# Softmax denominators: a logarithm and an exponential in two steps, and four heads inverted by VectorE

**Profiler page.** The page is one execution under the profiler, slowest core; times in us unless marked ns, Lnnn a source line. Parts: engine busy times, 40 slices in busy tenths (PEclk is TensorE's granted clock), DMA queues, the critical chain, the costliest instruction groups (busy, mean ns, idle before and its releaser), DMA issues.

```text
span 1866.4 us, 28715 instructions; the slowest of 8 cores (1854.8 to 1866.4 us)
## 1 busy us (share of the span) xinstructions
PE 1777.6 (95%) x9188; PEld 872.8 (47%) x9188; DVE 1195.4 (64%) x1801; ACT 1043.7 (56%) x1202; POOL 577.6 (31%) x774
## 2 busy tenths in 40 slices
PE   4899999999989999999999999999999999999995
PEld 2345666666534444444444444444444444444442
DVE  5686787888747775555555555555556756575786
ACT  3452788888872236666666666666665323232335
POOL 1010233333340004444444444444445100000075
PEclk9899999999999999999999999999999999999997
DMA  9883323334187745555555555554448576675829
GB/s 204 198 194 57 58 46 69 69 69 69 46 137 197 187 94 109 114 113 108 105 107 110 113 100 103 106 112 83 87 90 136 113 148 123 121 150 108 193 39 225
DMA packets 135794, 215.16 MB, mean 115 GB/s; under 512 B 78145, under 2 KB 96961, under 8 KB 129761
## 3 DMA queue, kind: packets, MB, share of 16 engines
q0 software_dynamic: 33024, 125.91, 39.7%
q1 hardware_dynamic: 102626, 87.42, 17.4%
HBM read 287.23 MB, written 29.36 MB: 170 GB/s over the span
## 4 chain that ended last, share of the span: by engine, by line
PE 85%; DMA 6%; ACT 3%; issue 3%; DVE 2%; POOL 0%; DVEq 0%; ACTq 0%; SPq 0%; POOLq 0%
PE ps L996 40%; PE ps L1028 17%; PE ps L914 6%; PE ps L874 6%; PE ps L894 5%; PE ps L831 4%; PE ps L783 3%; ACT slab L1198 2%; PE ps L770 2%; DMA slab<-xb 1%; DMA slab<-hscr 1%; DMA slab<-out 1%; DMA slab<-wk_p 1%; DMA slab<-wv_p 1%; DMA out<-slab 1%
## 5 line engine op out<-in xcount | busy, mean ns | idle before, releaser
L996 PE MATMUL ps<-slab 128*128 128x512 bf16 x3472 | 749.9, 379 | 1.6 <-ACT slab L1253 1.6
L996 PEld LDWEIGHTS ps<-slab 128*128 128x128 bf16 x3472 | 339.6, 98 | 411.8 <-issue 2.6
L1028 PE MATMUL ps<-slab 128*128 128x512 bf16 x1792 | 389.4, 380 | 6.6 <-DVE slab L1740 2.7
L1253 ACT COPY slab<-ps 128x512 f32<-128x512 f32 x310 | 181.4, 585 | 256.3 <-PE ps L996 255.2
L1198 ACT ACTIVATE slab<-ps 128x1024 bf16<-128x1024 f32 (+1 forms) x288 | 274.3, 976 | 41.9 <-PE ps L874 38.1
L1028 PEld LDWEIGHTS ps<-slab 128*128 128x128 bf16 x1792 | 175.4, 98 | 220.5 <-issue 11.8
L1245 ACT ACTIVATE slab<-slab,qt 128x2048 bf16<-128x2048 bf16 x124 | 241.5, 1997 | 13.8 <-DMA slab<-wg_p 10.4
L1296 ACT ACTIVATE slab<-slab,qt 128x4096 bf16<-128x4096 bf16 x28 | 103.9, 3710 | 235.8 <-DMA slab<-wd_p 235.8
L612 POOL TENSOR_TENSOR slab<-slab,mask_s 128x128 bf16<-128x128 bf16 (+1 forms) x320 | 120.9, 388 | 266.9 <-ACT slab L1198 265.5
L1603 DVE TENSOR_TENSOR slab<-ps,slab 128x512 f32<-128x512 f32 x62 | 42.8, 691 | 247.7 <-PE ps L996 238.4
L874 PE MATMUL ps<-slab 65*128 65x512 bf16 (+7 forms) x768 | 165.7, 317 | 17.3 <-ACT slab L1198 16.8
(11 more groups left out here) (136 smaller groups left out, 1812.4 us busy)
## 6 DMA issues: line engine op xcount, KB each, us to landing
slab<-wg_p POOLq DMA_DIRECT2D x64, 512.0 KB, 6.9
slab<-wu_p POOLq DMA_DIRECT2D x64, 512.0 KB, 7.0
slab<-wd_p POOLq DMA_DIRECT2D x64, 512.0 KB, 9.4
slab<-xb SPq DMA_DIRECT2D x16, 1024.0 KB, 7.2
hscr<-slab SPq DMA_DIRECT2D x24, 512.0 KB, 8.7
slab<-hscr SPq DMA_DIRECT2D x24, 512.0 KB, 20.4
slab<-wq_p POOLq DMA_DIRECT2D x8, 1024.0 KB, 9.2
slab<-xown SPq DMA_DIRECT2D x8, 1024.0 KB, 8.0
```

The source lines that it names most:

```text
L996: ins = e.matmul(bank(c, chain_bank(n, name)), weight(n, wn)[:, k * 128:(k + 1) * 128], tokens(tn, k), start=(k == 0 and m not in AFTER), ...
L1028: ins = e.matmul(dst, token_block(c, i // 2, an)[:, k, a * 128:(a + 1) * 128], weight_block(c, i, bn)[:, k * 512:(k + 1) * 512], start=(k ...
L1253: e.copy(out=c.cp[n % 2][m], in_=bank(c, chain_bank(n, PRODUCTS[m][0]))).then_inc(s.copied, 1)
```

**Timings so far.**

| what | value |
|---|---|
| median of 3 runs | 1863.03 us (1862.32 to 1953.67) |
| the profiled execution's own time | 1867.95 us, span 1866.4 us |
| cores, span | 1854.8 to 1866.4 us |
| busy: PE, DVE, ACT, POOL | 95%, 64%, 56%, 31% of the span |
| chain that ended last | PE 85%, DMA 6%, ACT 3%, issue 3%, DVE 2% |
| L874 and L894, matmul of 512 columns | 380 ns and 379 ns |
| L1510, reciprocal of 64 x 512 | 32 times, 3355 ns each |
| L1198, exponential | 288 times, 976 ns each |
| TensorE's granted clock over the span | 0.986 on the profiled core |

**Reference program.**

```python
scores = jnp.einsum('bhqd,bhkd->bhqk', q, k) / HEAD_DIM ** 0.5
scores = jnp.where(causal[None, None], scores, -jnp.inf)
probs = jax.nn.softmax(scores, axis=-1)
out = jnp.einsum('bhqk,bhkd->bhqd', probs, v)
...
return out @ wo
```

**Modification.** For heads 0 to 27 the logarithm stays where it was, behind the exponentials of the step in which the bank is full, and the Exp(-x) moves behind the exponentials of the step after it. For heads 28 to 31 ScalarE does neither; VectorE inverts the second half by a reciprocal, as it does the first.

```diff
+DEN_ACT = 28
...
+    def log_den(h, ch):
+        dr = (1 - (h // 4) % 2) * 64
+        den = bank(c, 4 + ch)[dr:dr + 64, :]
+        e.wait_ge(s.pv_mm, last_pv(h, ch) + 1)
+        own.inc(e.activation(out=den, in_=den, func=ACT.Ln, bias=0.0, scale=1.0))
+
     def inv_den(h, ch):
         odd = (h // 4) % 2
         nr, dr = odd * 64, (1 - odd) * 64
         den = bank(c, 4 + ch)[dr:dr + 64, :]
-        e.wait_ge(s.pv_mm, last_pv(h, ch) + 1)
-        own.inc(e.activation(out=den, in_=den, func=ACT.Ln, bias=0.0, scale=1.0))
         own.wait()
...
         h, st = divmod(i - LAG, 9)
-        if i >= LAG and st == 8:
-            inv_den(h, 1)
+        if 1 <= h <= DEN_ACT and st == 0:
+            inv_den(h - 1, 1)
+        if i >= LAG and st == 8 and h < DEN_ACT:
+            log_den(h, 1)
...
+        elif h < DEN_ACT:
+            e.wait_ge(s.den_rdy, h + 1)
         else:
-            e.wait_ge(s.den_rdy, h + 1)
+            dr = 64 - nr
+            e.wait_ge(s.att_done, 2 * h)
+            e.wait_ge(s.pv_mm, last_pv(h, 1) + 1)
+            own.inc(e.reciprocal(out=c.rden[nr:nr + 64, 512:1024], in_=bank(c, 5)[dr:dr + 64, :]))
+            own.wait()
```

**Estimate beforehand.** The prediction took TensorE to set the pace in attention. To the 1863 us before it added 0 +- 0.1 us for each of 28 heads and 1 us net lost in heads 28 to 30: 1864 us, range 1858 to 1868.

**Outcome.** Change in run time: +0.55%.

The changed kernel takes 1872.45 us against 1863.05 us before (medians of 18 runs each). In some runs of either kernel the cores of a die are slower as a whole, so the ratio counts only the runs without that: it is 1.0055, with a 95% interval of 1.004 to 1.007. The prediction was 1864 us, in a range of 1858 to 1868.

The account below looks back on a forecast made before the run.

Parts of the forecast that it names:

- That the wait would move and not vanish: Attention stage: TensorE's 16.8 us in 32 waits for ScalarE at the scores become waits for VectorE's multiplication at the value matmul.
- That it would keep its size to 0.1 us per head: Heads 0 to 27: the moved wait stays as long, a change of 0 +- 0.1 us for each of 28 heads.
- "1 us net" in heads 28 to 30: Overwriting matmul 0.55 us later per head, three times 1.7 us; ScalarE freed of 1.3 us per head returns some: 1 us lost.
- That the loss reaches the end: After the attention stage: what is lost or won there reaches the kernel's end, since TensorE is busy nearly throughout later.
- The way to a clear loss that it named: VectorE, 64% busy, cannot absorb the later start: 28 heads pay 0.83 us each, plus 4 x 0.55 us: 1888 us; slower: 0.02.
- The other bound: Attention stage: if all TensorE's waits for ScalarE at the scores vanished, 1847 us; faster by over 2%: 0.01.

**Why the prediction was right or wrong.**

The prediction named 1864 us, hardly a change, and the kernel took 1872.45 us, a loss of 9.4 us. The main cause is the second reciprocal of the last heads, with 5.2 of the 7.8 us that the attention stage lost (358.8 to 366.6 us, mean of the cores): it makes TensorE wait 1.7 to 2.1 us per head, and these waits are followed by stretches at the lower clock. The clock is worth 3.0 us, and the 2.2 us left beside it are the longer waits themselves, which cost 2.0 us on cores that kept their clock. The other 2.6 us are the split of Ln and Exp.

**That the wait would move and not vanish: right.** The prediction said that TensorE would no longer wait for ScalarE before the scores, but for VectorE's multiplication before the bank is overwritten, and as long. The trace shows 16.8 us of waiting for ScalarE become 1.2 us, and 20.5 us of waiting for VectorE appear, 5.5 of them in the last heads. It is the wait that sets the pace: when the multiplication freed the bank 0.27 us earlier in heads 0 to 27, with no less work on VectorE, the attention stage fell from 366.6 to 358.0 us; on cores whose clock stayed at 1.00 it took 356.8 to 357.0 us, against 363.6 us for the changed kernel held at 1.00.

**That it would keep its size to 0.1 us per head: right per head, taken for nothing in the sum.** With Ln and Exp split in heads 0 to 27 and the last four heads left as they were, the stage took 361.4 us, 2.6 us more, which is 0.09 us in each of 28 heads. The sum took the middle of "0 +- 0.1", and so carried 0 us for this term. In a head of the trace the way from the start of Ln to the overwriting matmul went from 3.05 to 3.18 us, where the prediction's figures give 428.6 - 425.60 = 3.00. Exp came 0.93 us later than before, not 0.83: the exponential let in took 1.02 us instead of 0.98, with a gap of 0.03 us on either side. And the matmul started 0.15 us after the end of the multiplication, where 0.07 was allowed.

**"1 us net" in heads 28 to 30: wrong, and this is the step that failed.** It took 0.55 us per head for the later bank, and let a freed ScalarE return a part. Head 28 became 4.99 - 4.30 = 0.69 us longer, since the hand-offs around the reciprocal and the multiplication took 0.35 us and not 0.2. With Ln and Exp left together and only the second reciprocals of the last four heads given to VectorE, the seven of eight cores whose granted clock stayed at 1.00 in the trace lost 2.0 us, about three times 0.69. So ScalarE returned nothing: its next exponentials need scores that stand behind the same value matmul, and in head 28 of the changed kernel it sat idle for 1.60 us until they came. And the sum had no term for TensorE's clock, the largest of all. In the kernel before, TensorE's waits in these heads are 1.05 to 1.18 us each (core 5) and the granted clock stays at 1.00 on all cores. In the changed kernel they are 1.7 to 2.1 us, and on all 8 cores the clock went to 0.50, which is 1.2 of 2.4 GHz, once or twice between 525 and 555 us: three value matmuls then take 1.06 us in place of 0.60. Seven matmuls put into each of these waits, whose results nobody reads, kept the clock at 1.00 on all cores, and the stage came down from 366.6 to 363.6 us and the kernel from 1873.09 to 1868.61 us, though TensorE still waited for the same multiplication. A reciprocal of half the columns (1.75 in place of 3.35 us) took the long wait and the fall away together, and the stage took 358.9 us. That the clock depends on how busy TensorE has been lately is what the Trainium skill says on its page "TensorE: Matmul & The Clock Gate", Part 1. The trace agrees, with 0.50 after the first of these waits on all 8 cores and 1.00 throughout when they are filled.

**That the loss reaches the end: right.** Where the changed kernel ran beside the kernel before, the mean of the 8 cores' whole times rose by 7.9 us (1857.05 to 1864.92), as the stage did by 7.8. The median, which is that of the slowest core and counts every run, rose by 9.4 us; where the other 1.6 us come from was not looked into.

**The way to a clear loss that it named** was VectorE with no room for the later start, at 1888 us. That didn't happen: VectorE's busy time rose by 34 us, of which 13.4 are the four reciprocals and 17.4 multiplications of 128x1024 behind the attention stage, and with no less to do, freeing the bank earlier was enough to win the time back. The other bound, 1847 us if all waits at the scores vanished, is 1846 by its own terms (1863.0 - 16.8); nothing else rests on it.

Left open is why, in the profiled executions, waits of the same length brought a fall on all 8 cores with both parts of the change and on only one of 8 with the reciprocals alone. A part of it may be chance: with the reciprocals alone the mean of the cores rose by 5.1 us over the nine timed runs that the ratio counts, and by 2.9 us (1860.2 to 1863.1), the least of the nine, in the one that was profiled. No run varied what comes ahead of these waits by itself.

**What to carry to other kernels.**

When a wait is taken away, look for the next one on the same buffer's way: follow it from the engine that fills it to the matmul that overwrites it, and count the hand-offs, before a gain is booked. A cost of 0.1 us is a term of the sum when 28 heads pay it. Where a change makes TensorE wait longer in a stretch in which it already waits, put its clock on the list of rivals, and compare the granted clock core by core in short windows; matmuls that nobody reads, placed in the wait, tell the clock's price from the wait's. One trace shows one execution: where the clock can fall or not, set its loss beside the mean of the cores over the timed runs (here 2.6 us in the stage of one trace, 5.1 us in the runs).

**What the runs showed of the hardware that was not expected.**

- Waits of TensorE of 1.7 to 2.1 us can be followed by a clock of 0.50 for 3 to 7 us (core 0 of the changed kernel: from about 527 to 531 and from 541 to 548 us). Behind waits of 1.05 to 1.18 us in the same heads of the kernel before no core shows one.
- The fall is not the same on all cores that run the same instructions: in both profiled executions of the changed kernel three cores fell once and five more than once (one of them three times), and one of eight fell with only the last heads' second reciprocals on VectorE.
- VectorE's reciprocal of 64x512 takes 3355 ns and of 64x256 1751 ns; ScalarE's Ln and Exp of 64x512 take 576 and 592 ns each. Where the result is waited for, the pair on ScalarE is the shorter way, by 3355 - 1168 = 2187 ns less the 0.15 us between the two.
